# Moving one normalise-and-add behind a matmul evacuation, and splitting one input load in halves

**Profile.** How to read it: one execution, slowest core, us unless ns; L and a number is a source line. 1 busy time by engine, 2 the same in 40 slices (tenths; PEclk the granted TensorE clock), 3 DMA queues, 4 the chain that set the end, 5 groups by cost and what they waited for, 6 DMA issues and landing times.

```text
span 2760.1 us, 32269 instructions; the slowest of 8 cores (2751.6 to 2760.1 us)
## 1 busy us (share of the span) xinstructions
PE 1825.8 (66%) x11296; PEld 1166.5 (42%) x11392; DVE 882.3 (32%) x1898; ACT 1079.5 (39%) x1733; POOL 603.7 (22%) x264
## 2 busy tenths in 40 slices
PE   0358766666777666666777666667776666677842
PEld 0135533444455434444554344444543344445520
DVE  1223333333333333333333333333333333333321
ACT  2123343444343334444433344444343444433333
POOL 0001222221122222221222222212222222122220
PEclk9999888888888888888888888888888888888875
DMA  5210000000000000000000000000000000000000
GB/s 144 74 25 8 16 24 31 31 31 31 31 16 24 24 31 31 31 31 31 26 14 31 24 31 31 31 31 31 9 31 23 31 31 31 31 31 16 16 16 31
DMA packets 23889, 83.89 MB, mean 30 GB/s; under 512 B 3760, under 2 KB 3760, under 8 KB 23728
## 3 DMA queue, kind: packets, MB, share of 16 engines
q1 hardware_dynamic: 14848, 47.72, 5.8%
q0 software_dynamic: 8880, 34.08, 3.1%
HBM read 48.24 MB, written 33.56 MB: 30 GB/s over the span
## 4 chain that ended last, share of the span: by engine, by line
PE 40%; ACT 21%; DVE 18%; issue 15%; POOL 3%; DMA 2%; DVEq 1%; ACTq 0%; SPq 0%; POOLq 0%
PE psm L397 25%; PE psm L438 8%; DVE big L556 5%; ACT big L541 4%; ACT big L618 3%; ACT big L631 3%; DVE stats L622 3%; ACT big L595 3%; DVE big L599 3%; POOL Ab L455 3%; PE pstq L373 2%; PE pstx L354 2%; DVE big L634 2%; ACT stats L475 2%; ACT big L583 1%
## 5 line engine op out<-in xcount | busy, mean ns | idle before, releaser
L397 PE MATMUL psm<-wch,big 128*128 128x512 bf16 x1953 | 504.1, 398 | 11.1 <-issue 6.6
L527 PE MATMUL psm<-big,wbh 128*128 128x256 bf16 x4096 | 474.9, 273 | 2.1 <-DVE big L362 2.1
L527 PEld LDWEIGHTS psm<-big,wbh 128*128 128x128 bf16 x4096 | 401.5, 98 | 56.1 <-issue 2.5
L373 PE MATMUL pstq<-idb,big 128*128 128x128 bf16 x512 | 74.9, 300 | 449.7 <-DVE big L634 338.9
L447 ACT ACTIVATE Ab<-psm,zcol,stats 128x512 f32<-128x512 f32 x128 | 99.0, 773 | 616.2 <-PE psm L438 612.1
L354 PE MATMUL pstx<-idf,big 128*128 128x128 f32 x512 | 135.3, 419 | 303.4 <-DMA big<-x 294.2
L397 PEld LDWEIGHTS psm<-wch,big 128*128 128x128 bf16 x2048 | 210.0, 103 | 262.7 <-issue 49.7
L455 POOL TENSOR_TENSOR Ab<-Ab,csbc 128x1024 f32<-128x1024 f32 x64 | 150.4, 2350 | 603.8 <-ACT Ab L447 603.8
L373 PEld LDWEIGHTS pstq<-idb,big 128*128 128x128 bf16 x512 | 44.5, 126 | 496.5 <-issue 496.5
L438 PE MATMUL psm<-qrs,big 128*128 128x512 bf16 x1023 | 246.7, 385 | 4.6 <-ACT Ab L447 3.5
L413 DVE SCALAR_TENSOR_TENSOR big<-psm,big 128x512 f32<-128x512 f32 x128 | 88.5, 691 | 503.3 <-PE psm L397 483.7
(11 more groups left out here) (72 smaller groups left out, 1861.7 us busy)
## 6 DMA issues: line engine op xcount, KB each, us to landing
big<-x SPq DMA_DIRECT2D x64, 512.0 KB, 3.7
y<-big POOLq DMA_DIRECT2D x32, 1024.0 KB, 4.5
big<-wbT SPq DMA_DIRECT2D x1, 4096.0 KB, 21.9
big<-wcT SPq DMA_DIRECT2D x1, 4096.0 KB, 16.6
big<-rhs SPq DMA_DIRECT2D x1, 4096.0 KB, 17.1
gbc<-gamma SPq DMA_DIRECT2D x1, 512.0 KB, 7.8
bbc<-beta SPq DMA_DIRECT2D x1, 512.0 KB, 8.2
ccbc<-bc SPq DMA_DIRECT2D x1, 512.0 KB, 10.6
```

The costliest lines, as they stand in the source:

```text
L373: items.append((lambda e, j=jj, i=ii, oo=o, pp=p: e.transpose(pstq[:, oo * 128:(oo + 1) * 128], q_[pp][:, i * D + j * 128: i * D + (j + 1) ...
L397: e.matmul(psm2[b][:, 0:512], hh[pp][:, kk * CT + ii * 128: kk * CT + (ii + 1) * 128], ww[:, kk * D + nn * 512: kk * D + (nn + 1) * 512], ...
L527: st=(idx == 0), sp=(idx == nmm - 1): e.matmul(psm1[b][:, oo * CT:(oo + 1) * CT], w[:, kk * D + jj * 128: kk * D + (jj + 1) * 128], xx[pp] ...
```

**Old kernel.**

| what | value |
|---|---|
| time before, median of 3 runs | 2763.31 us |
| the profiled execution: its time | 2761.65 us |
| its span in the profile (core 2, the slowest) | 2760.1 us |
| busy: PE, ACT, DVE, POOL | 1825.8, 1079.5, 882.3, 603.7 us |
| shares of the chain that ended last: PE, ACT, DVE, issue | 40%, 21%, 18%, 15% |
| mean granted TensorE clock of core 2 | 0.833 |

**Reference program.**

```
lam  = sigmoid(log_lambda_raw)
h_t  = lam * h_(t-1) + (1 - lam) * (x @ Wb.T + bb)        # along t
z    = layernorm(h @ Wc.T + bc + x) * gamma + beta        # eps 1e-5
r    = layernorm(x + z)
q    = round(r / s) per row, s = max|r| / 127             # int8 values
qr   = rhs quantised the same way per column, scale s_r
out  = layernorm(r + (q @ qr) * s * s_r)
```

**Patch.** The second half of the normalise of tile 1, `p1b_i(k-1, 1)`, and the load of tile 1 of chunk k+1 stand behind `mm1_pair(2)` in the program, where they stood ahead of `ln3a_i(k-2, 1)`. The load of tile 1 is cut into two transfers of 512 columns, with a name of their own each, and the first two groups of transposes wait for the first half alone. All other readers and writers of the tile name both halves.

```
     def x_load(c, i=None):
         ...
         for ii_ in tiles:
-            P.step("sync", lambda e, t=c * CT + ii_ * 128, pp=p, jj=ii_:
-                   e.dma_start(
-                x_[pp][:, jj * D:(jj + 1) * D],
-                bass.AP(xd, t * D, [[D, 128], [1, D]])),
-                writes=[f"x{p}t{ii_}"], dma=True)
+            if ii_ == 0:
+                P.step("sync", lambda e, t=c * CT, pp=p: e.dma_start(
+                    x_[pp][:, 0:D],
+                    bass.AP(xd, t * D, [[D, 128], [1, D]])),
+                    writes=[f"x{p}t0"], dma=True)
+            else:
+                for sn, d0 in (("a", 0), ("b", 512)):
+                    P.step("sync", lambda e, t=c * CT + 128, pp=p, dd=d0:
+                           e.dma_start(
+                        x_[pp][:, D + dd:D + dd + 512],
+                        bass.AP(xd, t * D + dd, [[D, 128], [1, 512]])),
+                        writes=[f"x{p}t1{sn}"], dma=True)
     def tx_pair(c, g):
-        xk0, xk1, xhk, xlk = f"x{p}t0", f"x{p}t1", f"xh{p}", f"xl{p}"
+        xk0 = f"x{p}t0"
+        xk1 = f"x{p}t1a" if g < 2 else f"x{p}t1b"
+        xhk, xlk = f"xh{p}", f"xl{p}"
     ...
         mm1_pair(1)
         if 1 <= k <= NCH:
             p2_i(k - 1, 0)
+        if 2 <= k:
+            ln3a_i(k - 2, 1)
+        mm1_pair(2)
+        if 1 <= k <= NCH:
             p1b_i(k - 1, 1)
         if 1 <= k and 2 <= k + 1 < NCH:
             x_load(k + 1, 1)
-        if 2 <= k:
-            ln3a_i(k - 2, 1)
-        mm1_pair(2)
         if 2 <= k:
             ln3b_i(k - 2, 0)
             ln3b_i(k - 2, 1)
         mm1_pair(3)
         if 1 <= k <= NCH:
             p2_i(k - 1, 1)
```

More of the change, by code:

```diff
@@ L323, in build_nc @@
             reads=["csrowd"], writes=["csbc"], dma=True)
-        P.alias(["x0t0", "x0t1", "x1t0", "x1t1", "vh0", "vh1"], ["wst"])
+        P.alias(["x0t0", "x0t1a", "x0t1b", "x1t0", "x1t1a", "x1t1b",
+                 "vh0", "vh1"], ["wst"])
         P.alias(["A0", "A1", "B0", "B1"], [f"rtst{j}" for j in range(NDT)])
@@ L425, in mid_a @@
                     ccbc[:], OP.add),
-                    reads=[f"x{p}t{i}", "ccbc"], writes=[f"A{p}"])
+                    reads=([f"x{p}t0"] if i == 0 else
+                           [f"x{p}t1a", f"x{p}t1b"]) + ["ccbc"],
+                    writes=[f"A{p}"])
             for i in range(NTT):
@@ L430, in mid_a @@
                     bbc[:], OP.add),
-                    reads=[f"x{p}t{i}", "bbc"], writes=[f"x{p}t{i}"])
+                    reads=([f"x{p}t0"] if i == 0 else
+                           [f"x{p}t1a", f"x{p}t1b"]) + ["bbc"],
+                    writes=[f"x{p}t0"] if i == 0 else
+                           [f"x{p}t1a", f"x{p}t1b"])
         def mm3_group(c, i, n):
@@ L590, in p1b_i @@
             p = c & 1
-            xk, Ak, Bk = f"x{p}t{i}", f"A{p}", f"B{p}"
+            xk, Ak, Bk = (f"x{p}t0" if i == 0 else f"x{p}t1a"), f"A{p}", f"B{p}"
+            xk2 = None if i == 0 else f"x{p}t1b"
             stk = f"stats{p}"
@@ L605, in p1b_i @@
                 x_[pp][:, ii * D:(ii + 1) * D], OP.mult, OP.add, accum_out=acc),
-                reads=[Ak, xk], writes=[Ak, stk])
+                reads=[Ak, xk] + ([xk2] if xk2 else []), writes=[Ak, stk])
         def p2_i(c, i):
```

**Forecast.** The prediction took the ACT and DVE chain, not TensorE, to bound the end of each step. 31 steps x 2.4 us = 74 us, and 2763 - 74 = 2689; it predicted 2690 us, range 2670 to 2722.

**Effect.** New time over old: 0.961, so faster.

The changed kernel takes 2659.07 us (median; 2763.45 us before, on the same chip): a ratio of 0.961, interval 0.959 to 0.964. That is 104 us faster, where 74 us were predicted. Ratios leave out executions that were clearly slower while one die showed a lower granted clock; medians are over all.

What follows compares the result with a forecast made beforehand.

Steps and rivals of the forecast that it cites:

- the order of ACT and DVE: End of each step: the back-and-forth ACT and DVE chain sets the end; moving the block saves 2.4 us a step.
- the round trip of the statistics: ACT's gap at the Ln of the third layer norm: 0.6 us of its 2.05 us was left standing.
- 2.4 us a step: ACT's order ahead of the step's last square: 1.01 + 2.05 - 0.6 us would come out.
- The claim that the multiply and add cost nothing behind the third evacuation: DVE's multiply and add run during ACT's 2.56 us of final normalising, so they add nothing to the chain.
- about 5 us of slack: Second x load: released about 2.9 us later, its tile still comes about 5 us ahead of the quantised one.
- time saved in that chain should come off the step: End of each step: TensorE waits there, so the 2.4 us saved between ACT and DVE shortens the step.
- The sum 31 x 2.4: Whole kernel: 31 steps have all the parts and each saves 2.4 us, 74 us in all.

**Why the prediction was right in its direction and too small.**

**The main cause is the order of ACT and DVE in the tail of each step**, as the prediction said. The normalise, multiply and add of tile 1 stood in front of a small statistic of the last layer norm, and ACT waited 1.01 and 2.05 us around it; behind the third mm1 evacuation they hold nothing up. With the move alone the kernel took 2658.77 us, with the whole change 2659.07 us; with only the x load split it did not change (ratio 1.001).

**The size in the chain was nearly right.** The prediction took 1.01 + 2.05 us out of ACT's order and left 0.6 us for the round trip of the statistics; the trace after shows 0.62 us there. It forecast 2.4 us a step (its terms make 2.46); the chain, from the last mm2 evacuation of a step to its last quantised tile, shrank by 2.57 us (42.00 to 39.43 us). Over 31 steps that is 80 us, not 74. The first of these 31 steps lacks the last layer norm, so 30 have all the parts where the prediction counted 31; but that one too became 3.03 us shorter. The claim that the multiply and add cost nothing behind the third evacuation held: DVE, done with them, waited another 0.65 us for ACT's fourth evacuation. The place matters: with the block behind the statistics but ahead of that evacuation the chain was only 1.80 us shorter, since the fourth evacuation then waited for scans that stood behind the add.

**The load was rightly left out of the sum.** The prediction left about 5 us of slack between the x tile and the quantised one; PE, done with the first x transposes, waits 4.57 us for q. The halves bring the transposes about 1 us forward, and PE waits for the quantised tile that much longer.

**The step that failed is "time saved in that chain should come off the step" and nothing else with it.** The sum 31 x 2.4 kept all other parts of a step as they were, and the measured 2659 us fell below the low end of its range, 2670. One part moved. PE stands idle at the end of a step and, in both kernels, begins the next mm2 matmuls at 1.2 GHz; how many of them run at that level is not fixed. The front of a step, from ACT's cast of the scanned chunk to its high bf16 part up to the first mm2 evacuation, took 13.29 us before and 12.58 us after. That is 0.71 us a step, 22 us over 31 steps, and with the chain's 80 us it makes 102 of the 104 us. The clock is what moved it: the rise to 2.4 GHz came 9.01 us behind the cast before and 7.59 us after, and half of this difference, since the matmuls start 0.43 us apart ahead of the rise and 0.22 us behind it, is the 0.71 us. Fronts with no mm2 matmul at 1.2 GHz, in other runs, took 11.93 us, so the low clock cost 1.36 us a step before and 0.65 us after, in the first mm2 group alone.

Why the clock rose earlier, the runs show in part. It is not the place of the x transposes ahead of the cast: with the first group of these held back by 5 us in the kernel before, the front stayed at 13.28 us. It goes with the length of the rest of the step: with one small scale computed three times in the kernel before, which put 0.68 us into the chain, the front fell by 0.65 us, the step stayed at 78.52 us, and the kernel at a ratio of 1.001. So the moment of the rise is not tied to the work just ahead of it, and it seems that a step that repeats settles where its length brings the rise to the same place again. The Trainium skill, page "TensorE: Matmul & The Clock Gate", Part 1, says that the monitor behind this gate runs freely and that the point of transition depends on where in its window the first matmul falls. These runs agree: the fronts of one kernel, after the change, lie between 12.18 and 14.28 us. That the step settles in this way is argued from the runs; no run shows what sets the moments of the rise.

The give has an end. With the block moved, the same addition to the chain (0.67 us) was met by only 0.21 us of front and cost 16 us; there, some fronts fell to 11.93 us, the shortest in any run, and soon a step met a late rise, with a front of up to 13.41 us. The size of the bonus, 0.71 us, could therefore not be read from the durations of the chain.

**What to carry to other kernels.**

On engines that run in program order, look for a large operation of one tile that stands in front of a small statistic of another, where the other engine waits for the statistic: moving the large one behind the next independent piece of work took 2.57 us out of each step here, without removing any work. Where TensorE pauses in every step and starts again at 1.2 GHz, do not take the rest of the step as constant: measure the chain and the front, the stretch that starts at the low clock, apart, since the front can hide a longer chain, or add to the gain of a shorter one. A change that is timed as "no difference" in such a loop may still have changed the chain, as one of 0.68 us a step did here.

**What the runs showed of the hardware that was not expected.**

Work of 0.68 us added to the critical chain of every step was free (2763.89 us, ratio 1.001), because the matmuls behind it then met the higher clock earlier (7.72 us behind the cast, not 9.01). Four kernels with chains between 42.00 and 42.68 us all had a step of 78.50 to 78.52 us; the two with a chain of 39.43 and 39.44 us had 75.23 us. With chains of 40.11 and 40.20 us in between, steps did not settle: single ones took from 75.07 to 77.09 us, and fronts fell to 11.93 us over several steps, then jumped to between 13.25 and 13.44 us, again and again. With the chain of 39.43 us there was one jump, to 14.28 us, and 26 of 29 fronts lay between 12.18 and 12.77 us.
